# Folding attention weights inside the first projection groups instead of in a stage of its own

### Which function is being tuned?

```python
# B=32, S=112, D=512, H=16 heads, K=128, D_CQ=384, R=64, D_C=128
q_hk  = (layernorm(x) @ Wq.T).reshape(b, s, H, K)
q_big = einsum('bshk,hkq->bshq', q_hk, w_kc_q)
q_r   = einsum('bshq,hqr->bhsr', q_big, W_qr)
k_r   = einsum('bld,hdr->bhlr', kv_rope, W_kr)
scores = einsum('bhsr,bhlr->bhsl', q_r, k_r)        # softmax, then ctx_c = attn @ kv_rope
ctx_lat = einsum('bhsd,hkd->bshk', ctx_c, w_kc_kv)
out = ctx_lat.reshape(b, s, H * K) @ Wo.T
# x = x + out; then layernorm, router, top 8 of 64 experts, x = x + experts
```

### What does the change do?

The opening stage is gone. The four first batches, the first two heads' query weights and `fa` of the third stand ahead of the first `qr`; in the first group, each pair of heads m is followed by `fb` and `fa` of the heads of the next pair, so that they are folded right before their `qr`. The output weights (`fo`) are folded during the second group, two heads for each pair. There are two buffers of query weights and two of output weights instead of three of each; `fa`, `fb` and `fo` write banks 4 and 5 in turn. The constants that the opening needs (identity, cols) have a semaphore of their own, `f_kr` is loaded by the SyncE queue, and the rotary step of batch 0 comes in the second group.

```diff
-FR = 3
+FR = 2
-def fold_steps():
-    s = []
-    for u in range(H + 1):
-        s += [("fa", u)] if u < H else []
-        s += [("fo", u - 1), ("fb", u - 1)] if u else []
-        i, r = divmod(u - 2, 3)
-        if 0 <= i < PG:
-            s.append((("ln1a", "ln1b", "ntr")[r], i))
-        if u == 8:
-            s.append(("wkr", 0))
-        if u == 1:
+def open_steps():
+    s = [("ln1a", (-1, 0)), ("fa", 0), ("ln1b", (-1, 0)), ("fa", 1), ("ln1a", (-1, 1)), ("ntr", (-1, 0)), ("fb", 0),
+         ("ln1b", (-1, 1)), ("ln1a", (-1, 2)), ("ntr", (-1, 1)), ("fb", 1), ("ln1b", (-1, 2)), ("ln1a", (-1, 3)),
+         ("fa", 2), ("wkr", 0), ("ntr", (-1, 2)), ("ln1b", (-1, 3)), ("ntr", (-1, 3))]
+    for m in range(2 * HP):
+        k, n = divmod(m, HP)
+        s.append(("qr", m))
+        if k == 0:
+            s += [(kind, u) for kind, u in (("fb", 2 * m + 2), ("fa", 2 * m + 3)) if u < H]
+        if n in (0, 2, 3, 5):
+            s.append(("ln1a", (k, (0, 2, 3, 5).index(n))))
+        if m:
+            s.append(("qp", m - 1))
+            s += [("store", m - 1)] if (m - 1) % 2 else []
+        if n in (1, 3, 4, 6):
+            s.append(("ntr", (k, (1, 3, 4, 6).index(n))))
+        if n in (0, 2, 3, 5):
+            s.append(("ln1b", (k, (0, 2, 3, 5).index(n))))
+        if k == 0:
+            s += [(kind, u) for kind, u in (("fb", 2 * m + 3), ("fa", 2 * m + 4)) if u < H]
+        else:
+            s += [("fo", 2 * n), ("fo", 2 * n + 1)]
+        if k and n == 2:
             s += [("consts", 0), ("rope", 0)]
     return s
...
# SyncE
-            load_fold(0)
+            sp.dma_start(f_q[0][:, :], wquery[0]).then_inc(fq_in[0], 16)
             for i in range(2):
                 sp.dma_start(xs[i][:, :], x[i]).then_inc(xs_in[i], 16)
             for u in range(1, FR):
-                load_fold(u)
+                sp.dma_start(f_q[u][:, :], wquery[u]).then_inc(fq_in[u], 16)
+            sp.dma_start(f_kr[:, :, :], wkrT.rearrange("(n a) r d -> (a r) n d", a=2)).then_inc(wkr_in, 16)
...
+                    elif kind == "fb":
+                        if n + FR < H:
+                            bank, m = plan.use(region, 0, kind, n)
+                            sp.wait_ge(ready[bank], m + 1)
+                            sp.dma_start(f_q[n % FR][:, :], wquery[n + FR]).then_inc(fq_in[n % FR], 16)
+                        elif n == H - 1:
+                            for u in range(FR):
+                                sp.dma_start(f_o[u][:, :], woutput[u]).then_inc(fo_in[u], 16)
+                    elif kind == "fo" and n + FR < H:
+                        bank, m = plan.use(region, 0, kind, n)
+                        sp.wait_ge(ready[bank], m + 1)
+                        sp.dma_start(f_o[n % FR][:, :], woutput[n + FR]).then_inc(fo_in[n % FR], 16)
...
# ScalarE
+            act.dma_start(ident[:, :], ident_t).then_inc(id_in, 16)
+            act.dma_start(cols[:, :], cols_t).then_inc(id_in, 16)
             act.dma_start(kvr[0:S, 0:2, 0:S], steps_t).then_inc(cst_in, 16)
...
-            act.dma_start(f_kr[:, :, :], wkrT.rearrange("(n a) r d -> (a r) n d", a=2)).then_inc(wkr_in, 16)
             act.dma_start(router[:, :, :], routerT.rearrange("(c p) e -> p c e", p=P)).then_inc(small_in, 16)
+            act.wait_ge(zero_made, 1)
+            for u in range(2):
+                rows = slice(TOK + u * CAP, TOK + (u + 1) * CAP)
+                act.dma_start(n2_rows[rows, :], n2w[0:CAP, :]).then_inc(rows_out[u], 16)
...
# PE, in qr
-                        for tb in (range(8) if region == "phead" else (4, 5)):
+                    if region == "phead" and n == 0:
+                        for i in range(PG):
+                            tb, tn = plan.use(region, 0, "ntr", (-1, i))
+                            pe.wait_ge(free[tb], tn + 1)
...
+                    if region == "phead" and n < HP:
+                        for u in range(2 * n, 2 * n + 2):
+                            tb, tn = plan.use(region, 0, "fb", u)
                             pe.wait_ge(free[tb], tn + 1)
```

More of the change, by code:

```diff
@@ L123, in body_steps, with project_steps @@
     return s
-def fold_steps():
-    s = []
-    for u in range(H + 1):
-        s += [("fa", u)] if u < H else []
-        s += [("fo", u - 1), ("fb", u - 1)] if u else []
-        i, r = divmod(u - 2, 3)
-        if 0 <= i < PG:
-            s.append((("ln1a", "ln1b", "ntr")[r], i))
-        if u == 8:
-            s.append(("wkr", 0))
-        if u == 1:
+def open_steps():
[21 more added lines that the diff above has]
+        if k and n == 2:
             s += [("consts", 0), ("rope", 0)]
     return s
-def project_steps(first, last):
+def project_steps(last):
     s = []
@@ L151, in project_steps @@
             s.append(("ln1a", (k, (0, 2, 3, 5).index(n))))
-        if m or not first:
-            s.append(("qp", m - 1))
-            s += [("store", m - 1)] if (m - 1) % 2 else []
+        s.append(("qp", m - 1))
+        s += [("store", m - 1)] if (m - 1) % 2 else []
         if more and n in (1, 3, 4, 6):
@@ L195, in region @@
                 put((kind, *n), s_bank())
-            elif kind in ("fa", "fo", "logits"):
+            elif kind == "logits":
                 put((kind, n, 0), s_bank())
-            elif kind == "qr" or kind == "ntr" and name == "fold":
+            elif kind == "qr":
                 put((kind, n, 0), ACC + n % 2)
@@ L206, in region @@
                 put((kind, n, 0), ACC)
-            elif kind in ("kvtr", "ntr", "fb"):
+            elif kind in ("kvtr", "ntr", "fa", "fb", "fo"):
                 put((kind, n, 0), t_bank())
@@ L241, in attention_then_experts @@
     plan = Banks()
[L242 to L245, removed]
+    plan.region("phead", open_steps(), 1)
+    plan.region("pbody", project_steps(False), NPP - 2)
+    plan.region("plast", project_steps(True), 1)
     plan.region("head", body_steps(True, False), 1)
@@ L345, in attention_then_experts @@
         xs = [qm(f"xs{i}", [S, D]) for i in range(2)]
[L346 to L355, removed]
+        under = ExitStack()
+        f_kr = under.enter_context(nc.sbuf_tensor("f_kr", [P, HP, DC], F32))
+        under.close()
         qst = [qm(f"qst{i}", [P, PG, HQ, S]) for i in range(2)]
+        f_a = [qm(f"f_a{i}", [P, R]) for i in range(2)]
+        f_q = [qm(f"f_q{i}", [P, QCH * K + QCH * R + D]) for i in range(FR)]
+        f_o = [qm(f"f_o{i}", [P, DC + D]) for i in range(FR)]
         proj.close()
@@ L437, in attention_then_experts @@
         free = [sem(f"bank_free{i}") for i in range(8)]
+        id_in = sem("id_in")
         cst_in = sem("cst_in")
@@ L509, in nT_at @@
         def nT_at(region, n):
-            return (0, n) if region == "fold" else ((n[0] + 1) % 2, n[1])
+            return (n[0] + 1) % 2, n[1]
         def quarter(eng, p, n):
@@ L520, in ln1_batch @@
         def ln1_batch(region, p, n):
-            if region == "fold":
-                return n, n % 2
             k, i = n
@@ L527, in parts @@
         def parts(eng, region_steps):
-            region_steps("phead", 0, project_steps(True, False))
+            region_steps("phead", 0, open_steps())
             with eng.Fori(1, NPP - 1) as p:
-                region_steps("pbody", p, project_steps(False, False))
-            region_steps("plast", NPP - 1, project_steps(False, True))
+                region_steps("pbody", p, project_steps(False))
+            region_steps("plast", NPP - 1, project_steps(True))
             region_steps("head", 0, body_steps(True, False))
@@ L539, in _ @@
         def _(sp):
-            def load_fold(u):
-                sp.dma_start(f_q[u % FR][:, :], wquery[u]).then_inc(fq_in[u % FR], 16)
-                sp.dma_start(f_o[u % FR][:, :], woutput[u]).then_inc(fo_in[u % FR], 16)
-            load_fold(0)
+            sp.dma_start(f_q[0][:, :], wquery[0]).then_inc(fq_in[0], 16)
             for i in range(2):
@@ L590, in load_unit @@
                                  ).then_inc(qp_in[n % 2], 16)
-            project("phead", 0, project_steps(True, False))
+            project("phead", 0, open_steps())
+            sp.dma_start(kvin[1][:, :, :], ctx[1].rearrange("(p j) d -> p j d", j=LB)).then_inc(kv_in[1], 16)
+            sp.wait_ge(rope_done, 1)
+            sp.dma_start(kvin[0][:, :, :], ctx[2].rearrange("(p j) d -> p j d", j=LB)).then_inc(kv_in[0], 16)
+            for u in range(2):
+                sp.dma_start(x2[u][:, :], x[u]).then_inc(xr_in[u], 16)
             with sp.Fori(1, NPP - 1) as p:
-                project("pbody", p, project_steps(False, False))
+                project("pbody", p, project_steps(False))
             for u in range(2):
@@ L597, in _ @@
                 load_unit(0, u)
-            project("plast", NPP - 1, project_steps(False, True))
+            project("plast", NPP - 1, project_steps(True))
             for u in range(2):
@@ L667, in _ @@
             last.then_inc(pad_made, 1)
-            pool.wait_ge(cst_in, 16 * 6)
+            pool.wait_ge(id_in, 16 * 2)
```

(32 more changed lines are left out.)

### What did one profiled run look like?

The page is one execution under the profiler, slowest core; times in us unless marked ns, Lnnn a source line. Parts: engine busy times, 40 slices in busy tenths (PEclk is TensorE's granted clock), DMA queues, the critical chain, the costliest instruction groups (busy, mean ns, idle before and its releaser), DMA issues.

```text
span 1740.4 us, 27411 instructions
## 1 busy us (share of the span) xinstructions
PE 1585.3 (91%) x8677; PEld 1233.2 (71%) x8677; DVE 987.4 (57%) x2253; ACT 757.5 (44%) x1895; POOL 679.3 (39%) x556
## 2 busy tenths in 40 slices
PE   6899999899999999999999999999999867777776
PEld 5677777788888888888888788888888743333332
DVE  3556564566666666666666666666666542323322
ACT  2333333655555555555555555555555311111111
POOL 1000000655555555554554555454555212222322
PEclk8999999999999999999999999999999968888888
DMA  7644453214221111121112111211211059988885
GB/s 245 208 162 157 160 171 135 65 46 145 73 62 47 57 59 53 46 61 57 52 46 72 46 51 56 59 48 56 59 50 47 29 173 292 304 285 284 290 290 128
DMA packets 78703, 205.58 MB, mean 118 GB/s; under 512 B 8491, under 2 KB 34373, under 8 KB 71429
## 3 DMA queue, kind: packets, MB, share of 16 engines
q1 hardware_dynamic: 68702, 184.92, 32.6%
q0 software_dynamic: 7264, 18.09, 4.5%
q10 hardware_dynamic: 2630, 1.43, 0.3%
HBM read 150.52 MB, written 53.90 MB: 117 GB/s over the span
## 4 chain that ended last, share of the span: by engine, by line
PE 47%; DMA 16%; DVE 15%; issue 11%; ACT 9%; POOL 1%; DVEq 0%; ACTq 0%; POOLq 0%; SPq 0%
PE bank L1285 36%; DMA out_rows<-ysum,si 13%; ACT prob L779 5%; DVE probTl L914 5%; DVE negmax L904 3%; PE bank L1238 3%; ACT ctxTh L791 2%; DMA f_q<-in_wquery 2%; DVE ctxTl L920 2%; PE bank L1153 1%; DMA xg<-n_rows,gi 1%; PE bank L1384 1%; PE bank L1277 1%; DVE mask L981 1%; ACT qpTh L808 1%
## 5 line engine op out<-in xcount | busy, mean ns | idle before, releaser
L779 ACT ACTIVATE prob<-bank,negmax 128x375 f32<-128x375 f32 x448 | 255.8, 574 | 418.2 <-DVE negmax L904 418.2
L699 POOL TENSOR_TENSOR prob<-prob,rinv 128x1500 f32<-128x1500 f32 x112 | 301.0, 2687 | 258.5 <-DVE rinv L909 258.5
L704 POOL TENSOR_TENSOR qpTl<-qpf,qpTh 128x512 fp32r<-128x512 f32 x112 | 144.3, 1288 | 255.2 <-ACT qpTh L808 255.2
L904 DVE TENSOR_REDUCE negmax<-bank 128x1 f32<-128x375 f32 x448 | 226.8, 539 | 27.6 <-PE bank L1285 19.8
L914 DVE TENSOR_TENSOR probTl<-bank,probTh 125x512 fp32r<-125x512 f32 x336 | 211.1, 684 | 16.3 <-ACT probTh L786 16.0
L920 DVE TENSOR_TENSOR ctxTl<-bank,ctxTh 128x512 fp32r<-128x512 f32 (+1 forms) x128 | 78.5, 624 | 239.0 <-ACT ctxTh L791 239.0
L1285 PE MATMUL bank<-w_oh,ctxTh 128*112 128x512 f32 x512 | 203.2, 397 | 2.9 <-DVE x L939 1.5
L1285 PE MATMUL bank<-w_ol,ctxTh 128*112 128x512 f32 x512 | 202.1, 395 | 0.0
L1285 PE MATMUL bank<-w_oh,ctxTl 128*112 128x512 f32 x512 | 202.0, 395 | 0.0
L786 ACT CAST probTh<-bank 125x512 fp32r<-125x512 f32 x336 | 173.7, 594 | 1.3 <-PE bank L1238 1.3
L1285 PE MATMUL bank<-probTh,kvh 125*128 125x512 f32 (+1 forms) x384 | 148.8, 387 | 26.6 <-DVE kvTl L930 26.6
(11 more groups left out here) (144 smaller groups left out, 2932.3 us busy)
## 6 DMA issues: line engine op xcount, KB each, us to landing
w13s<-in_w SPq DMA_DIRECT2D x32, 1536.0 KB, 7.7
qp_rows<-qst SPq DMA_DIRECT2D x32, 896.0 KB, 4.2
qpf<-qp_rows SPq DMA_DIRECT2D x96, 256.0 KB, 2.7
w2s<-in_w SPq DMA_DIRECT2D x32, 768.0 KB, 10.4
f_q<-in_wquery SPq DMA_DIRECT2D x16, 544.0 KB, 4.1
n_rows<-n2w SPq DMA_DIRECT2D x32, 252.0 KB, 2.4
xs<-in_x SPq DMA_DIRECT2D x32, 224.0 KB, 4.3
x<-in_x SPq DMA_DIRECT2D x32, 224.0 KB, 2.6
```

What stands on the lines that cost most here:

```text
L699: nc.gpsimd.tensor_tensor(prob[n % 2][:, :, :], prob[n % 2][:, :, :], rinv[:, n % 2, :].rearrange("s (h l) -> s h l", l=1).broadcast_to([P ...
L704: nc.gpsimd.tensor_tensor(qpTl[n % 2][:, :], qpf[n % 2][:, :], qpTh[n % 2][:, :].bitcast(F32), ALU.subtract).then_inc(q_split, 1)
L779: nc.scalar.activation(prob[n % 2][:, j, :], banks[bank][:, 0:L], ACT.Exp, bias=negmax[:, n % 2, j:j + 1], accum_out=rsum[:, n % 2, j:j + ...
L904: nc.vector.tensor_reduce(negmax[:, n % 2, j:j + 1], banks[bank][:, 0:L], AX.X, ALU.max, negate=True).then_inc(max_done, 1)
```

### What were the times without the change?

| | |
|---|---|
| median of 3 runs | 1740.3 us (1738.91 to 1740.47) |
| profiled execution, its own time / span | 1742.28 us / 1740.4 us |
| PE busy | 1585.3 us (91%) |
| VectorE / ScalarE busy | 987.4 us (57%) / 757.5 us (44%) |
| GpSimd busy | 679.3 us (39%) |
| mean granted TensorE clock | 0.958 |
| PE busy from 0 to 20 us, 20 to 45, 45 to 70 | 8.51, 20.69, 20.76 us |
| PE busy from 100 to 125 us | 25.00 us |
| granted clock from 20 to 45 us | 0.80 |
| DMA share from 45 to 70 us, from 100 to 125 us | 0.86, 0.44 |
| load of x for one batch (224 KB), issue to landing | 4.3 us median |
| store of projected queries (896 KB), issue to landing | 4.2 us median |

### What happened to the run time?

New time over old: 1.0119, so slower.

| | before | after |
|---|---|---|
| median | 1739.6 us (1738.86 to 1740.47, 4 runs) | 1761.0 us (1756.63 to 1762.51, 4 runs) |
| ratio, 95% interval | | 1.0119 [1.0099, 1.0139] |
| profiled execution, its own time / span | 1742.3 / 1740.4 us | 1756.6 / 1754.8 us |
| first projection matmul | 70.71 us | 25.66 us |
| end of the second projected group | 128.6 us | 151.3 us |

The kernel became slower by 1.2%. The loss is complete when the second group ends: 22.8 us there, 22.1 us at the end of routing. The experts behind it took 326.6 us in the profile of before and 318.9 us in this one, with the same instructions.

The account below looks back on a forecast made before the run. PE was taken as the limit once projections start, weight loads as the limit of the opening before. The terms -43.7 + 35.5 + 5 + 2 + 3 gave +1.8 us, so 1742 us was predicted, between 1733 and 1751.

Parts of the forecast that it names:

- Without its stage the opening ends at 27 us, a gain of 43.7 us: Opening before the first projection: four batches and a second round of loads still needed, so first projection at 27 us, -43.7 us.
- 35.5 us of fold work come onto PE in the two groups: First two projected groups: the remaining 13 fa, 14 fb and 16 fo add 9 + 12 + 14.6 = 35.5 us on PE.
- Two buffers in place of three cost 5 us of waits for query weights: Between folds: buffer and load alternate, 4.1 us load against 3.0 us PE work; some 0.8 us in six rounds, +5 us.
- The store ahead of the loads costs 2 us: Load queue: the store of projected queries stands ahead of weight loads in the same queue, +2 us.
- The slow clock costs 3 us, once, at the first projection: Start of projections: PE comes from an almost idle opening; the same fa took 1.51 us there, 0.85 later; +3 us.
- Nothing for VectorE: Two projected groups: the sum held no term for VectorE; its in-order work was named only for the opening.
- The strongest case for a faster kernel: Loads land in 3 us and hide, opening ends at 24 us, matmuls fill load waits: about 1733 us; faster had chance 0.27.

### Why was the prediction wrong?

The main cause: in the two first projection groups the folded work waits for weight loads that come late, and behind these waits TensorE falls to its lower clock. With the reloads of the weight buffers left out, the two groups were over at 130.7 us, with them at 151.3 us, before the change at 128.6 us. So the late loads make 20.6 of the 22.8 us lost: 9.8 us as idle time of PE and 10.7 us as matmuls that took longer. With all loads kept but made early, by a third weight buffer and by issuing the stores behind the loads, the two groups were over at 133.2 us.

The prediction was 1742 us, between 1733 and 1751; measured were 1761.0 us. Its sum was +1.8 us; at the end of the second group it was +22.8 us. Step by step:

1. *Without its stage the opening ends at 27 us, a gain of 43.7 us.* The number was right within 1.3 us (25.66 us, a gain of 45.0 us), the reason only in part. The prediction named the second round of input loads and the in-order work of VectorE and ScalarE. The long pieces of the chain in the opening are two loads of query weights (7.18 and 5.55 us); PE waited 9.6 us for these weights and 1.4 us for a normalized batch. So that the number came out is in part luck.
2. *35.5 us of fold work come onto PE in the two groups.* Right within 1.3 us. With no reloads PE was busy for 96.5 us in a stretch whose counterpart had 57.4 us; 2.3 of the 39.1 us more are the first projection at the lower clock, so the work is 36.8 us.
3. *Two buffers in place of three cost 5 us of waits for query weights.* Nearly right as a wait (7.0 us), and the reason was right: a third weight buffer took these waits away. The price was too low, as it left out the clock behind them: with the third buffer alone the two groups ended 15.9 us earlier, a part of which is shorter waits for output weights.
4. *The store ahead of the loads costs 2 us.* The mechanism is right, its size was wrong. The prediction weighed only the transfer in front of query weight loads. What happened is in the second group, where it saw no wait: SyncE waits for the eviction that the store needs (in two of the four cases VectorE first has a batch's statistics to do), then the store goes out, and the loads of output weights follow. The four that PE waited for landed 4.9 to 5.5 us after their issue, and PE waited 7.1 us in all. With only the stores put behind the loads these waits were gone, the waits for query weights fell from 7.0 to 6.1 us, and the two groups ended 11.5 us earlier, where the prediction had 2 us. The Trainium skill, page "DMA: Bandwidth & Descriptors", section "Queues, rings and completion order", says that each DMA engine takes the descriptors of a ring in their order. By that rule the descriptors of a load are taken up behind those of a store that was issued ahead of it, and the traces agree: over the loads of output weights the median from issue to landing was 4.8 us with the stores ahead and 3.5 us with the stores behind.
5. *The slow clock costs 3 us, once, at the first projection.* This is the step that failed most. The 2.3 us at the start are there, but the clock fell again and again: 0.83, 0.94, 0.94 and 0.94 in four windows of 30 us, 10.7 us of longer matmuls. The profile of before had shown it: in the opening stage PE waited for the same loads, and between 20 and 45 us the granted clock was 0.80. The slow `fa` that the prediction quotes from there (1.51 us at 21.21 us) stands right behind a wait of 3.98 us, and at 14.64 us, ahead of that wait, the same work took 0.83 us. The prediction took it as a matter of an idle start and priced it once; the change moved such waits to where there had been none. With the waits partly filled by useless matmuls the clock stayed up in three of the four windows; with the reloads left out, and also with all of them kept but early, it read 1.00. The Trainium skill, page "TensorE: Matmul & The Clock Gate", section "HAM oscillation — how this bites in real kernels", describes a matmul kernel that goes back to the lower clock at each wait for a load and pays for every tile anew. The trace agrees in kind, though not at every wait: 107.19 us of PE time for work that took 96.52 us without the waits.
6. *Nothing for VectorE.* The sum had no term for PE waiting on the in-order splits. With no load waits 8.7 us of PE idle time were left, most of it ahead of projections that need VectorE's lower parts and of folds that need the bank from which VectorE makes one. With the late loads such waits came to 4.3 us; so part of them hides behind the loads.

The account of the 22.8 us: -45.0 for the opening, +36.8 for the moved work, +2.3 for the first projection at the lower clock, +10.7 for the clock later on, and idle time of 18.5 us against 0.5 us, of which 14.1 us are load waits. That is +22.8 us.

The strongest case for a faster kernel assumed that loads land in 3 us and hide. Even with no load wait at all it is not faster: with three buffers and the stores behind the loads the kernel took 1744.1 us against 1740.0 us, ratio 1.0019 [0.9995, 1.0043]. Its first projection started at 27.45 us, so the opening gave back 43.3 us; spent were 39.6 us of PE work, the slow start included, and 8.2 us of further idle time, in waits for VectorE.

What stays open: not each wait was followed by a slow clock (after the load waits at 73.6 and 79.3 us, of 1.1 and 1.5 us, it read 1.00), and no run here shows what decides it.

### What carries over to other kernels?

When work with its own loads moves into a stage that PE fills, count its waits twice: as idle time, and as the slower clock behind it. Here the two were about equal (9.8 and 10.7 us). A profile in which the old place of the work shows a lowered clock is the warning.

In an in-order issuing engine, look at what stands ahead of each load: the event that a store waits for can delay the load as much as the store's bytes do. In the case at 100 us the load went out 1.6 us after its buffer was free, and with the stores ahead the median load took 1.3 us longer. Issue loads first where the store has slack; that alone gave back 11.5 us. And dissolving a stage gains at most its idle time and what the lower clock cost there: of the 70.7 us here PE was busy for 50.0.

### What did the runs show of the hardware?

The clock fell behind a short wait: PE waited 1.11 us for a load up to 53.98 us, and then the granted clock was 0.72 from 54 to 57 us and 0.71 from 57 to 60 us, while PE worked without a pause. Behind the waits of 1.09 and 1.47 us at 73.6 and 79.3 us it stayed at 1.00.

The granted clock reads 1.00 at the first projection (25.66 to 30 us), but its matmuls follow each other at 0.37 us, as at half clock, and 12 of them take 4.82 instead of 2.48 us. In the profile of before it likewise reads 1.00 up to 20 us, while the six matmuls of `fa` take 1.51 us at 4.92 and 10.22 us and 0.83 us at 14.64 us. So early in these traces the time between like matmuls is the better witness.
